# Causal attention in a fused two-layer decoder: late chain over eight heads, values apart from keys, query rounding on ScalarE

## The chip, the cores and the metric

One core of a Trainium2 chip runs the whole program. The metric is device time in microseconds, lower is better. Engines: TensorE (PE in the profile, its weight loads PEld), VectorE (DVE), ScalarE (ACT), GpSimd (POOL), and the DMA queue of SyncE (SP). Each engine works through its own instruction stream in order; semaphores tie the streams together.

## The reference

Two sequences of 512 tokens, width 128, go through six residual stages, each behind a layer norm without parameters:

```python
x = x + _L0_attn_ref(_layernorm(x), ...)      # A: linear attention, 16 heads
x = x + _L0_xattn_ref(ctx, _layernorm(x), ...)  # X: 8 heads, keys are tokens and context
x = x + _L0_ffn_ref(_layernorm(x), ...)       # F: main net + top 2 of 8 experts per sequence
x = x + _L1_attn_ref(_layernorm(x), ...)      # D: causal attention, 8 heads, one key/value head
x = x + _L1_xattn_ref(_layernorm(x), ctx, ctx, mask, ...)  # E: masked cross attention, 77 keys
x = x + _L1_ffn_ref(_layernorm(x), ...)       # M: router, 8 experts, top 2 per token
```

The causal attention, which matters here:

```python
q = (x @ Wq + bq).reshape(Bsz, Tlen, NUM_HEADS, HEAD_DIM)
kv = x @ Wkv + bkv
k, v = (kv[..., :HEAD_DIM], kv[..., HEAD_DIM:])
...
q = q + pe[None, None, :, :]
k = k + pe[None, :, :]
scores = jnp.einsum('bhqd,bkd->bhqk', q, k) * scale
scores = jnp.where(causal[None, None, :, :], scores, jnp.finfo(scores.dtype).min)
probs = jax.nn.softmax(scores, axis=-1)
attn = jnp.einsum('bhqk,bkd->bhqd', probs, v)
out = jnp.transpose(attn, (0, 2, 1, 3)).reshape(Bsz, Tlen, NUM_HEADS * HEAD_DIM)
return out @ Wo
```

## The kernel before, in words

The program is written by hand: one function per engine, and lists of items (`X_LATE`, `F_ITEMS`, `D_LATE`, `M_ITEMS`, lines 87 to 114) that `follow` walks through on every engine. An item such as `("keys", "D", 0)` calls, on each engine that has a function of this name, that engine's part of the step. So one list fixes the order of a step relative to others on five in-order streams.

Attention heads are numbered 0 to 31 in one row: 0 to 15 are stage X (8 heads for each sequence), 16 to 31 stage D (16 to 23 sequence 0, 24 to 31 sequence 1). The stages overlap. Stage F fills TensorE between X and D. While the D heads of sequence 1 run, the chain of stage E and the router of stage M for sequence 0 are worked in between (`late_chain(0)`, lines 71 to 75, 17 items placed by `D_LATE`, line 102); that of sequence 1 goes between the expert chunks (`M_ITEMS`, line 109).

A D head, `gh`, on the loop of each engine (lines 591, 798, 1221, 1661):

- TensorE: transposes of probabilities for key tiles 3 and 2 (turn 0 and 1, `d_turn`, line 1471), first scores of head gh+1 (512 keys wide, bank 4), output projection of head gh-1 (which needs uT of it), the "start" items, weighing 0, turn 2, `d_queries(gh + 2)`, second scores of gh+1 (384 wide, bank 5), weighing 1, turn 3, third scores (256), the "middle" items, weighing 2, fourth scores (128), the "end" items, weighing 3. A product of precision hi/lo takes three matmuls (`mm3`), plain fp32 two passes.
- VectorE: copy of turn 1, maximum of scores 0, start, reciprocal, `d_query` (line 1028: q_full = queries + bias + positions, then q_hi, its rounding to fp32r), maximum of scores 1, copy of turn 3, reciprocal, maximum 2, middle, maximum 3, reciprocal, end.
- ScalarE: eviction of uT of head gh-1, copy of turn 0, start, exponential 0, copy of turn 2, exponentials 1 and 2, middle, exponential 3, end.
- GpSimd: `split_w(gh + 3)` (query weights to hi and lo), start, `normalise(gh + 1, 0)` (line 480: probabilities times the reciprocal sum), `split_q(gh + 2)` (line 474: q_lo = q_full - q_hi), `normalise(gh + 1, 1)`, middle, `normalise` 2 and 3, end, `m_split` (expert weights to hi and lo).

Turn k of a head waits for `normalise` k. The scores of tiles 2 and 3 wait for exponentials 0 and 1, which free their banks. Items of the late chain: `stats` (VectorE, then a power on GpSimd), `hat` (VectorE), `turnx` (TensorE, evicted by ScalarE), `E_q`, `E_s`, `E_exp`, `E_t`, `E_o`, `E_ln`, then the same norm for M, `split` and `M_router`, `M_lang` (a chain of small VectorE instructions around an exponential), `M_best` (the same), `M_gates`, `M_b2`.

`keys` (lines 855 and 1287) for stage D: TensorE makes the keys, waits on `d_k_full` for VectorE's eviction, and makes the values; VectorE evicts, rounds and splits the keys and evicts the values.

In head 31 the slots of the scores hold the first expert chunks (`D_FILL`): `m_hidden` (line 1636) and `m_output` (line 1647). Their banks are `M_H` and `M_Y` (line 265); bank 3 also serves the late chain of sequence 0. The second `hidden` waits for the b2 addition of sequence 0. ScalarE's first gelu needs a table load behind the exponentials.

Of the kernel before, what the change touches and what calls it, by code (L numbers as in the profile page):

```python
# [7 lines left out]
P = 128  # L8
# [72 lines left out]
def chunks(first, end):  # L81
# [16 lines left out]
    ("chunk", 14), ("turnx", "D", 0), ("chunk", 15), ("split", "D", 0), ("chunk", 16), ("keys", "D", 0),  # L98
    ("chunk", 17), ("queries", 16), ("chunk", 18), ("chunk", 19), ("queries", 17), ("chunk", 20), ("chunk", 21),
    ("scores", 16, 0), ("chunk", 22), ("scores", 16, 1), ("chunk", 23), ("scores", 16, 2), ("scores", 16, 3)]  # L100
# [3 lines left out]
    19: [[("turnx", "D", 1)], [], []], 20: [[("split", "D", 1)], [], []], 21: [[("keys", "D", 1)], [], []],  # L104
    24: [[("x_add", "D", 0)], late_d[0], late_d[1]], 25: late_d[2:5], 26: late_d[5:8], 27: late_d[8:11],
    28: late_d[11:14], 29: late_d[14:17]}
D_FILL = [[("hidden", 0)], [("hidden", 1)], [("chunk", 0)], [("chunk", 1)]]

late_m, M_ITEMS = [[("x_add", "D", 1)], *late_chain(1)], [("chunk", 2)]
for n in range(3, 30):  # L110
# [12 lines left out]
def build(nc, t):  # L123

    ctx = ExitStack()
    with ctx:
# [56 lines left out]
        def tiled(ap):  # L183
            return ap.rearrange("p (n d) -> p n d", d=P)
# [79 lines left out]
        D_S, D_T, D_R, D_U, D_W_BANK = (4, 5), (6, 7), 2, 0, 1  # L264
        F_H, F_Y, M_H, M_Y = (0, 1), (2, 3), (2, 3), (4, 5)
        TR_BANK = {"A0": 0, "A1": 4, "X0": 1, "X1": 6, "F0": 6, "F1": 4, "D0": 6, "D1": 3, "E0": 3, "M0": 3,
# [348 lines left out]
        def _(act):  # L615
# [129 lines left out]
            def x_turned_hi(gh, k):  # L745
# [5 lines left out]
                a.copy(pT_hi[k][0:n, :], bank[X_T[k % 2]][0:n, :]).then_inc(pT_hi_s, 1)  # L751

            def d_turned(gh, k):
                hd = Head(gh)
                act.wait_ge(t_mm, hd.c0 + k + 1)
                act.wait_ge(v_mm, Head(gh - 1).c0 + k + 1)
                lo = hd.chunk(k) * P
                a.copy(pT[k][:, lo:S], bank[D_T[k % 2]][:, lo:S]).then_inc(pT_act, 1)
# [34 lines left out]

            do["scores"] = exp_scores
            follow(do, F_ITEMS)
            do["hidden"], do["chunk"] = m_gelu, lambda n: m_gelu(n + 2)
            act.wait_ge(ld["M_b1"], 16)
            for gh in range(HEADS, 2 * HEADS):
# [7 lines left out]
                d_turned(gh, 2)  # L806
                exp_scores(gh + 1, 1) if more else follow(do, D_FILL[1])
                exp_scores(gh + 1, 2) if more else follow(do, D_FILL[2])
                follow(do, middle)
# [11 lines left out]
        def _(dve):  # L821
# [33 lines left out]
            def keys(kind, b):  # L855
# [9 lines left out]
                else:  # L865
# [4 lines left out]
                                       ALU.subtract).then_inc(keys_ready, 1)  # L870
                if kind == "D":
                    dve.wait_ge(d_v_mm, b + 1)
                    v.tensor_tensor(values[b][:], tiled(bank[V_BANK[b]]),
                                    row("D_bv").unsqueeze(1).to_broadcast((P, NT, P)), ALU.add).then_inc(d_v_ready, 1)

# [152 lines left out]
            def d_query(gh):  # L1028
                hd = Head(gh)
                dve.wait_ge(r_mm, gh + 1)  # L1030
                dve.wait_ge(q_ready, gh - 1)
                v.scalar_tensor_tensor(q_full[hd.p][:], bank[D_R], col("D_bq", 1, hd.h), const("peT", S), ALU.add,  # L1032
                                       ALU.add).then_inc(q_first, 1)
                dve.wait_ge(q_first, gh - HEADS + 1)
                dve.wait_ge(s_mm, (gh - 1) * NT)
                v.tensor_copy(q_hi[hd.p][:], q_full[hd.p][:]).then_inc(q_hi_s, 1)

# [31 lines left out]
            def d_turned(gh, k):  # L1069
# [6 lines left out]
            do = {"stats": ln_stats_of, "hat": ln_hat_of, "split": split_z, "keys": keys, "tokens": tokens, "x_add": x_add,  # L1076
                  "F_gate": f_gate, "F_split": f_split, "F_out": f_out, "E_s": e_s_piece,
                  "E_o": e_o_piece, "E_ln": e_ln_piece, "M_router": m_router, "M_lang": m_lang, "M_best": m_best, "M_b2": m_b2}
# [142 lines left out]
            for gh in range(HEADS, 2 * HEADS):  # L1221
# [6 lines left out]
                if more:  # L1228
                    reciprocals(gh + 1, 0)
                if gh + 2 < 2 * HEADS:  # L1230
                    d_query(gh + 2)
                if more:
                    max_scores(gh + 1, 1)
                d_turned(gh, 3)
# [33 lines left out]
        def _(pe):  # L1268
# [18 lines left out]
            def keys(kind, b):  # L1287

                if kind == "D":
                    pe.wait_ge(ln_xT, ln_index("D", b) + 1)  # L1290
                    mm(bank[K_BANK[b]], D_Wkv[:, 0:P], xT[b][:, 0:S]).then_inc(d_k_mm, 1)
                    pe.wait_ge(d_k_full, b + 1)
                    for i in range(NT):
                        last = mm(tile_of(V_BANK[b], i), xT[b][:, i * P:(i + 1) * P], D_Wkv[:, P:2 * P])
                    last.then_inc(d_v_mm, 1)

# [77 lines left out]
            def m_b2(b):  # L1374

                pe.wait_ge(m_gT, b + 1)
                for i in range(NT):
# [4 lines left out]
                  "E_q": e_q_piece, "E_s": e_s_piece, "E_t": e_t_piece, "E_o": e_o_piece,  # L1382
                  "M_router": m_router, "M_gates": m_gates_piece, "M_b2": m_b2}

# [251 lines left out]
            def m_hidden(n):  # L1636
# [6 lines left out]
                if n == 1:  # L1643
                    pe.wait_ge(b2_added, 1)
                hidden(F_CHUNKS + n, M_H[n % 2], u % NE, u // NE, n % NM)

            def m_output(n):
                u = n // NM
                if n == 0:
                    pe.wait_ge(m_w2_ld, 16)  # L1650
                if n % NM == 0 and u >= 2:
                    pe.wait_ge(y_added, u - 1)
# [115 lines left out]
```

## Time and profile before

| | |
|---|---|
| median of 3 runs | 546.65 us (545.49 to 548.08) |
| the profiled execution | 544.2 us |
| its span, first to last instruction | 542.2 us |
| busy: PE, PEld, DVE, ACT, POOL | 496.1, 419.6, 313.2, 268.9, 191.7 us |
| mean granted TensorE clock | 0.984 of full |

The profile is of one execution. Busy time counts work, not semaphores or branches; matmuls are pipelined and their ends modelled. The granted clock is a share of 2.4 GHz, so 0.5 is 1.2 GHz. "Idle before, releaser" is the idle time of an engine ahead of an instruction and what ended it. Some 2 us of the execution lie outside the span.

### The profile page before, as it was taken

To read this page: it belongs to the slowest core of one execution; us is meant where nothing else is said; L and a number is where in the kernel's file an instruction comes from. 1 tells how busy PE (TensorE), PEld (TensorE's weight loads), DVE (VectorE), ACT (ScalarE), POOL (GpSimd) and SP (SyncE) were. 2 spreads that over 40 slices of the span, in tenths; PEclk is the share of its full clock that TensorE was granted. 3 is DMA by queue.
4 is the path that set the end of the run, shared out by engine and by line. 5 is a ranking of instruction groups with operands and counts; after the bars stand their busy time and mean duration, and the time that the engine had idled before them with its cause. 6 is when DMAs were issued, how large, how long until landed. Compare 5 with 4: busy or idle time off the path is not lost.

```text
span 542.2 us, 8978 instructions
## 1 busy us (share of the span) xinstructions
PE 496.1 (91%) x3156; PEld 419.6 (77%) x3156; DVE 313.2 (58%) x868; ACT 268.9 (50%) x576; POOL 191.7 (35%) x290
## 2 busy tenths in 40 slices
PE   4976898999999999998899999989889999889997
PEld 2875787888898888787687777767557888879996
DVE  5467767877778677733547676666883224541211
ACT  2123666557665666656344543445334446464442
POOL 4223333423433334512427775766644201000000
PEclk9997899999999999999999999999898999999999
DMA  8900000000000021003500000000000000000000
GB/s 245 275 1 1 0 2 0 2 1 2 0 1 2 1 46 44 0 2 88 157 1 2 21 21 21 21 0 22 19 1 0 2 1 2 0 1 21 0 2 21
DMA packets 17441, 14.17 MB, mean 26 GB/s; under 512 B 2899, under 2 KB 14325, under 8 KB 17397
## 3 DMA queue, kind: packets, MB, share of 16 engines
q1 hardware_dynamic: 17397, 13.60, 9.1%
q8 instruction: 26, 0.43, 0.3%
q14 instruction: 18, 0.15, 0.1%
HBM read 13.07 MB, written 0.52 MB: 25 GB/s over the span
## 4 chain that ended last, share of the span: by engine, by line
PE 69%; DVE 17%; issue 5%; ACT 4%; POOL 3%; DMA 1%; POOLq 0%; DVEq 0%; ACTq 0%
PE psum L1270 60%; PE psum L1433 6%; DVE neg_max L1045 3%; PE psum L1479 2%; DVE xhat L843 2%; DVE pT_lo L1066 2%; POOL rstd L439 1%; PE psum L1284 1%; DVE bn L832 1%; ACT pT_hi L751 1%; ACT probs L742 1%; DVE q_full L1032 1%; DVE z_lo L853 1%; DVE x L1253 1%; DMA x<-x_dram 1%
## 5 line engine op out<-in xcount | busy, mean ns | idle before, releaser
L485 POOL TENSOR_SCALAR probs<-probs,rdenom 128x589 f32<-128x589 f32 (+4 forms) x128 | 82.4, 647 | 151.9 <-DVE rdenom L1060 150.3
L742 ACT ACTIVATE probs<-psum,neg_max 128x592 f32<-128x592 f32 (+4 forms) x128 | 82.2, 642 | 100.9 <-DVE neg_max L1045 100.7
L1045 DVE TENSOR_REDUCE neg_max<-psum 128x1 f32<-128x592 f32 (+4 forms) x128 | 79.9, 625 | 32.8 <-PE psum L1270 32.6
L1270 PE MATMUL psum<-k_hi,q_hi 128*128 128x296 f32 (+1 forms) x192 | 70.4, 367 | 6.4 <-ACT probs L742 4.6
L1270 PEld LDWEIGHTS psum<-M_w,h_full 128*128 128x128 f32 x512 | 66.7, 191 | 5.6
L646 ACT ACTIVATE h_full<-psum,M_b 128x512 f32<-128x512 f32 x64 | 43.9, 687 | 53.4 <-PE psum L1270 52.8
L1270 PE MATMUL psum<-M_w,h_full 128*128 128x128 f32 x512 | 67.1, 275 | 0.0
L1066 DVE TENSOR_TENSOR pT_lo<-psum,pT_hi 128x512 fp32r<-128x512 f32 (+1 forms) x80 | 53.1, 680 | 24.1 <-ACT pT_hi L751 24.0
L1270 PE MATMUL psum<-z_hi,w_hi 128*128 128x512 f32 x120 | 58.3, 486 | 3.6 <-ACT probs L742 1.7
L1270 PE MATMUL psum<-k_lo,q_hi 128*128 128x296 f32 (+1 forms) x192 | 59.8, 312 | 0.0
L1270 PE MATMUL psum<-k_hi,q_lo 128*128 128x296 f32 (+1 forms) x192 | 59.7, 311 | 0.0
L751 ACT CAST pT_hi<-psum 128x512 fp32r<-128x512 f32 (+1 forms) x80 | 45.1, 584 | 11.5 <-PE psum L1433 11.5
L1270 PE MATMUL psum<-pT,values 128*128 128x128 f32 (+3 forms) x128 | 49.2, 467 | 0.4 <-DVE pT L1074 0.4
L1270 PEld LDWEIGHTS psum<-k_hi,q_hi 128*128 128x128 f32 x192 | 37.4, 195 | 15.2 <-ACT probs L742 11.5
L1253 DVE SCALAR_TENSOR_TENSOR x<-psum,gates,x 128x128 f32<-128x128 f32 x64 | 18.0, 344 | 53.6 <-PE psum L1270 53.6
L1270 PE MATMUL psum<-z_lo,w_hi 128*128 128x512 f32 x120 | 47.8, 399 | 0.5 <-DVE z_lo L853 0.5
L1270 PE MATMUL psum<-z_hi,w_lo 128*128 128x512 f32 x120 | 47.6, 397 | 0.0
L1433 PE MATMUL psum<-consts,probs 128*128 128x128 f32 (+1 forms) x320 | 46.5, 275 | 1.2 <-POOL probs L485 0.3
L1433 PEld LDWEIGHTS psum<-consts,probs 128*128 128x128 f32 (+1 forms) x320 | 38.5, 142 | 9.7 <-DVE pT_lo L1066 1.8
L1270 PEld LDWEIGHTS psum<-k_lo,q_hi 128*128 128x128 f32 x192 | 37.7, 196 | 1.1
L1270 PEld LDWEIGHTS psum<-k_hi,q_lo 128*128 128x128 f32 x192 | 37.2, 194 | 0.8
L1270 PE MATMUL psum<-pT_hi,tok_hi 128*128 128x512 f32 x64 | 26.8, 418 | 4.5 <-DVE tok_lo L879 1.4
(240 smaller groups left out, 914.4 us busy)
## 6 DMA issues: line engine op xcount, KB each, us to landing
M_w<-M_w_dram SPq DMA_DIRECT2D x8, 256.0 KB, 2.7
F_W1e<-F_W1e_dram SPq DMA_DIRECT2D x4, 256.0 KB, 3.0
F_W2e<-F_W2e_dram SPq DMA_DIRECT2D x4, 256.0 KB, 3.0
consts<-consts_dram SPq DMA_DIRECT2D x1, 524.5 KB, 5.5
x<-x_dram SPq DMA_DIRECT2D x2, 256.0 KB, 3.1
X_WqT<-X_WqT_dram SPq DMA_DIRECT2D x1, 512.0 KB, 6.9
X_WkT<-X_WkvT_dram SPq DMA_DIRECT2D x1, 512.0 KB, 8.3
X_WvT<-X_WkvT_dram SPq DMA_DIRECT2D x1, 512.0 KB, 6.8
```

Of the source, the lines that this page charges most:

```text
L439: g.tensor_tensor(rstd[:, b], var_eps[:, b], minus_half[:], ALU.pow).then_inc(ln_rstd, 1)
L485: g.tensor_scalar(probs[hd.p][:, i, 0:n], probs[hd.p][:, i, 0:n], rdenom[:, hd.p, i:i + 1], 1.0, ALU.mult, ALU.mult).then_inc(probs_ready, 1)
L646: a.activation(h_full[g % 4][:], src, func, bias=bias).then_inc(h_gelu, 1)
L742: a.activation(dst, src, ACT.Exp, bias=neg_max[:, hd.p, i:i + 1], accum_out=sums[:, hd.p, i:i + 1]).then_inc(exp_done, 1)
L751: a.copy(pT_hi[k][0:n, :], bank[X_T[k % 2]][0:n, :]).then_inc(pT_hi_s, 1)
L843: last = v.tensor_scalar(xhat[b][:, i, :], x[b][:, i, :], mv[:, b, i, 0:1], rstd[:, b, i:i + 1], ALU.subtract, ALU.mult)
L1045: v.tensor_reduce(neg_max[:, hd.p, i:i + 1], scores, axes, ALU.max, negate=True).then_inc(max_ready, 1)
L1066: v.tensor_tensor(pT_lo[k][0:n, :], bank[X_T[k % 2]][0:n, :], pT_hi[k][0:n, :], ALU.subtract).then_inc(pT_lo_s, 1)
L1253: last = v.scalar_tensor_tensor(x[b][:, i, :], bank[M_Y[u % 2]][:, i * P:(i + 1) * P], gates[b][:, i, e:e + 1], x[b][:, i, :], ALU.mult, A ...
L1270: return nc.tensor.matmul(out, lhsT, rhs, start=start, stop=stop, skip_group_check=True)
L1433: return nc.tensor.transpose(bank[X_T[k % 2]][0:n, i * P:(i + 1) * P], probs[gh % 2][:, i, k * P:k * P + n], ident)
L1479: last = nc.tensor.transpose(bank[D_T[k % 2]][:, i * P:(i + 1) * P], probs[hd.p][:, i, c * P:(c + 1) * P], ident)
```

## The change

Four edits. The late chain of sequence 0 starts at the same head, 24, and is spread to head 31 with free slots between dependent items; its last two items move to the start of `M_ITEMS`, and the expert banks and waits follow. The value product is an item of its own, one step (sequence 0) or one head (sequence 1) after the keys. VectorE takes the second maximum ahead of `d_query`. The rounding q_hi moves from VectorE to ScalarE, after exponential 1; `split_q` on GpSimd stays where it was.

```diff
-    ("chunk", 17), ("queries", 16), ("chunk", 18), ...
+    ("chunk", 17), ("values", 0), ("queries", 16), ("chunk", 18), ...
...
 D_LATE = {
...
-    24: [[("x_add", "D", 0)], late_d[0], late_d[1]], 25: late_d[2:5], 26: late_d[5:8], 27: late_d[8:11],
-    28: late_d[11:14], 29: late_d[14:17]}
+    22: [[("values", 1)], [], []],
+    24: [[("x_add", "D", 0)], late_d[0], []], 25: [late_d[1], late_d[2], []], 26: [late_d[3], late_d[4], late_d[5]],
+    27: [late_d[6], late_d[7], []], 28: [late_d[8], late_d[9], []], 29: [late_d[10], late_d[11], []],
+    30: [late_d[12], [], late_d[13]], 31: [late_d[14], [], []]}
...
-late_m, M_ITEMS = [[("x_add", "D", 1)], *late_chain(1)], [("chunk", 2)]
+late_m, M_ITEMS = [[("x_add", "D", 1)], *late_chain(1)], [*late_d[15], ("chunk", 2), *late_d[16]]
...
-        F_H, F_Y, M_H, M_Y = (0, 1), (2, 3), (2, 3), (4, 5)
+        F_H, F_Y, M_H, M_Y = (0, 1), (2, 3), (2, 5), (4, 3)
...
+            def d_query_hi(gh):
+
+                act.wait_ge(q_first, gh - HEADS + 1)
+                act.wait_ge(s_mm, (gh - 1) * NT)
+                a.copy(q_hi[gh % 2][:], q_full[gh % 2][:]).then_inc(q_hi_s, 1)
...
-            do["scores"] = exp_scores
+            do["scores"], do["queries"] = exp_scores, d_query_hi
...
                 exp_scores(gh + 1, 1) if more else follow(do, D_FILL[1])
+                if gh + 2 < 2 * HEADS:
+                    d_query_hi(gh + 2)
                 exp_scores(gh + 1, 2) if more else follow(do, D_FILL[2])
...
-                if kind == "D":
-                    dve.wait_ge(d_v_mm, b + 1)
-                    v.tensor_tensor(values[b][:], tiled(bank[V_BANK[b]]),
-                                    row("D_bv").unsqueeze(1).to_broadcast((P, NT, P)), ALU.add).then_inc(d_v_ready, 1)
+
+            def values_of(b):
+                dve.wait_ge(d_v_mm, b + 1)
+                v.tensor_tensor(values[b][:], tiled(bank[V_BANK[b]]),
+                                row("D_bv").unsqueeze(1).to_broadcast((P, NT, P)), ALU.add).then_inc(d_v_ready, 1)
...
-                dve.wait_ge(q_first, gh - HEADS + 1)
-                dve.wait_ge(s_mm, (gh - 1) * NT)
-                v.tensor_copy(q_hi[hd.p][:], q_full[hd.p][:]).then_inc(q_hi_s, 1)
...
                 if more:
                     reciprocals(gh + 1, 0)
+                    max_scores(gh + 1, 1)
                 if gh + 2 < 2 * HEADS:
                     d_query(gh + 2)
-                if more:
-                    max_scores(gh + 1, 1)
                 d_turned(gh, 3)
...
-                    pe.wait_ge(d_k_full, b + 1)
-                    for i in range(NT):
-                        last = mm(tile_of(V_BANK[b], i), xT[b][:, i * P:(i + 1) * P], D_Wkv[:, P:2 * P])
-                    last.then_inc(d_v_mm, 1)
+
+            def values_of(b):
+                pe.wait_ge(d_k_full, b + 1)
+                for i in range(NT):
+                    last = mm(tile_of(V_BANK[b], i), xT[b][:, i * P:(i + 1) * P], D_Wkv[:, P:2 * P])
+                last.then_inc(d_v_mm, 1)
...
                 if n == 1:
-                    pe.wait_ge(b2_added, 1)
+                    pe.wait_ge(exp_done, 2 * HEADS * NT)
                 hidden(F_CHUNKS + n, M_H[n % 2], u % NE, u // NE, n % NM)
...
                 if n == 0:
                     pe.wait_ge(m_w2_ld, 16)
+                if n == NM:
+                    pe.wait_ge(b2_added, 1)
```

## Rows read from the trace of the kernel before

**Rows 1.** The page, first part: busy time, share of the span, instructions.

```profile
PE 496.1 (91%) x3156; PEld 419.6 (77%) x3156; DVE 313.2 (58%) x868; ACT 268.9 (50%) x576; POOL 191.7 (35%) x290
```

**Rows 2.** Busy time by stretch: from:to, length, PE, PEld, DVE, ACT, POOL, clock, DMA.

```profile
293.10:323.10 30.00, 30.00 (x186) 22.80 (x185) 21.65 (x59) 14.88 (x46) 22.88 (x34) 1.00 0.07 19
323.10:333.30 10.20, 9.36 (x58) 6.80 (x57) 6.96 (x16) 3.66 (x12) 5.19 (x8) 1.00 0.00 0
333.30:340.60 7.30, 7.30 (x48) 5.58 (x47) 4.46 (x12) 3.62 (x12) 5.40 (x8) 1.00 0.14 38
347.90:355.80 7.90, 7.90 (x51) 6.05 (x49) 5.97 (x20) 3.55 (x11) 5.79 (x10) 1.00 0.13 35
355.80:367.20 11.40, 9.39 (x57) 7.04 (x56) 7.45 (x18) 4.63 (x15) 7.39 (x12) 1.00 0.00 0
367.20:376.60 9.40, 8.74 (x60) 7.06 (x59) 5.70 (x18) 5.24 (x21) 5.93 (x9) 1.00 0.12 31
376.60:386.90 10.30, 8.23 (x47) 5.74 (x46) 8.47 (x30) 3.71 (x12) 6.50 (x12) 0.92 0.00 1
386.90:397.80 10.90, 10.53 (x64) 8.17 (x62) 8.43 (x20) 4.04 (x13) 6.08 (x9) 0.92 0.09 26
397.80:411.50 13.70, 10.14 (x54) 6.90 (x53) 9.66 (x41) 4.14 (x15) 6.42 (x9) 0.91 0.00 0
411.50:418.60 7.10, 7.10 (x45) 5.64 (x44) 3.35 (x9) 3.74 (x12) 1.28 (x2) 0.93 0.00 0
418.60:427.30 8.70, 8.66 (x54) 6.92 (x52) 1.15 (x3) 5.12 (x9) 3.12 (x4) 1.00 0.01 2
```

**Rows 3.** Timeline of head 23: start, duration, engine, line, what [idle before, releaser].

```profile
336.36 0.34 PE L1270 MATMUL psum<-k_hi,q_hi 128*128 128x384 f32 x1
...
336.56 0.75 DVE L1032 SCALAR_TENSOR_TENSOR q_full<-psum,cols,consts 128x512 f32<-128x512 f32 x1 [0.50 <-PE psum L1270]
...
336.88 0.23 PE L1270 MATMUL psum<-causal_bf,ident_bf 128*128 128x128 bf16 x1
...
337.34 0.43 DVE L1036 CAST q_hi<-q_full 128x512 fp32r<-128x512 f32 x1
...
337.69 0.55 DVE L1045 TENSOR_REDUCE neg_max<-psum 128x1 f32<-128x384 f32 x1
...
337.85 1.27 POOL L478 TENSOR_TENSOR q_lo<-q_full,q_hi 128x512 fp32r<-128x512 f32 x1 [0.80 <-DVE q_hi L1036]
...
339.24 0.58 POOL L485 TENSOR_SCALAR probs<-probs,rdenom 128x384 f32<-128x384 f32 x1
...
340.61 0.48 PE L1270 MATMUL psum<-k_hi,q_hi 128*128 128x512 f32 x1
```

**Rows 4.** ScalarE's instructions that write uT: min, median, max duration in ns.

```profile
L766 ACT COPY uT<-psum x32: 573/586/589, 68.6 to 427.3; 128x512 f32<-128x512 f32 x32
```

**Rows 5.** Timeline where TensorE waited for a `normalise`, before head 16.

```profile
284.69 1.41 POOL L485 TENSOR_SCALAR probs<-probs,rdenom 128x512 f32<-128x512 f32 x2 [3.64 <-DVE rdenom L1060]
...
286.41 0.50 PE L1270 MATMUL psum<-k_hi,q_hi 128*128 128x512 f32 x1
```

**Rows 6.** Timeline of stage F, the value product of sequence 0.

```profile
271.11 1.16 PE L1270 MATMUL psum<-D_Wkv,xT 128*128 128x128 f32 x8 [0.85 <-DVE xhat L862]
```

**Rows 7.** Timeline of head 28: the normalisation for stage M beside GpSimd's work.

```profile
387.60 2.46 DVE L843 TENSOR_SCALAR xhat<-x,mv,rstd 128x128 f32<-128x128 f32 x4 [0.55 <-POOL rstd L439]
```

**Rows 8.** Busy time of VectorE alone, in `E_ln` and in `M_lang`.

```profile
379.00:382.10 3.10, 3.02 (x7) 1.00 0.00 0
397.90:401.40 3.50, 3.23 (x21) 1.00 0.00 0
```

**Rows 9.** Timeline of head 31: ScalarE's table load, and "hidden 2" on TensorE.

```profile
419.33 1.28 ACT L646 ACT_TABLE_LOAD   x1
...
422.33 0.48 PE L1270 MATMUL psum<-z_hi,w_hi 128*128 128x512 f32 x1
```

More of the change, by code:

```diff
@@ L98 @@
     ("chunk", 14), ("turnx", "D", 0), ("chunk", 15), ("split", "D", 0), ("chunk", 16), ("keys", "D", 0),
-    ("chunk", 17), ("queries", 16), ("chunk", 18), ("chunk", 19), ("queries", 17), ("chunk", 20), ("chunk", 21),
+    ("chunk", 17), ("values", 0), ("queries", 16), ("chunk", 18), ("chunk", 19), ("queries", 17), ("chunk", 20), ("chunk", 21),
     ("scores", 16, 0), ("chunk", 22), ("scores", 16, 1), ("chunk", 23), ("scores", 16, 2), ("scores", 16, 3)]
@@ L1076, in _ @@
             do = {"stats": ln_stats_of, "hat": ln_hat_of, "split": split_z, "keys": keys, "tokens": tokens, "x_add": x_add,
-                  "F_gate": f_gate, "F_split": f_split, "F_out": f_out, "E_s": e_s_piece,
+                  "values": values_of, "F_gate": f_gate, "F_split": f_split, "F_out": f_out, "E_s": e_s_piece,
                   "E_o": e_o_piece, "E_ln": e_ln_piece, "M_router": m_router, "M_lang": m_lang, "M_best": m_best, "M_b2": m_b2}
@@ L1382, in _ @@
                   "E_q": e_q_piece, "E_s": e_s_piece, "E_t": e_t_piece, "E_o": e_o_piece,
-                  "M_router": m_router, "M_gates": m_gates_piece, "M_b2": m_b2}
+                  "values": values_of, "M_router": m_router, "M_gates": m_gates_piece, "M_b2": m_b2}
             def queries(gh, bk):
```

## Prediction, made before the changed kernel was run

> **What bounds the kernel now.** I read the page first, then a table of busy time by stretch, then the timeline of one regular head, then the places where it stops. The page says that TensorE is busy for 496.1 of 542.2 us [rows 1], so only two things can pay: its idle time and its time at a low clock. Both have to be looked for by stage, and the change touches one: the causal attention and the end of the feed-forward before it.
>
> I call "body g" what the engines do between the eviction of the output of head g-1 and that of head g, for g = 16 to 31. [rows 2] show them: the first row is bodies 17 to 20, the second is body 21, the third body 23, the others bodies 24 to 31. Bodies 17 to 20 have TensorE busy for 30.00 of 30.00 us; body 23 for 7.30 of 7.30. Bodies 24 to 31 take 79.4 us. If each took what its TensorE work needs, they would take some 66 us: 7.3 for a regular body plus the late products. The other 13 us are the chain of the second cross attention and of the router for sequence 0. In bodies 25 to 29 TensorE is idle for 2.0, 0.7, 2.1, 0.4 and 3.6 us, and the granted clock is 0.92, 0.92 and 0.91 in bodies 27 to 29, where it fell to 1.2 GHz twice.
>
> The second thing to see is body 23 closely [rows 3]. TensorE starts the second scores of the next head (the 384-wide product, "S1") at 336.36 and the first scores of the head after the border ("S0") at 340.61: 4.25 us, all product after product. S0 comes behind the transposes of turn 1 of the next head, which need the second `normalise` on GpSimd. That one ends at 339.24 + 0.58 = 339.82; where TensorE really waited for one, S0 came 0.31 us behind its end (286.10 to 286.41, [rows 5]), so it would be in time until 340.30: 0.5 us of slack. It stands on GpSimd's queue behind `split_q` (q_lo, 337.85, 1.27 us). So TensorE bounds a regular body, with half a microsecond to the next bound.
>
> **The change, part by part.** *Second maximum ahead of the query eviction, rounding on ScalarE.* VectorE's order was q_full (0.75), q_hi (0.43), maximum (0.55); it becomes maximum, q_full, and the rounding moves to ScalarE between the second and third exponential. Step by step in body 23, from [rows 3]: S1's last product ends at 336.88 + 0.23 = 337.11. The maximum can start at 337.15, where it started at 337.69. q_full follows at 337.62 (neighbours on VectorE overlap by 0.08: q_hi's row begins at 337.34 and lasts 0.43, the maximum starts at 337.69) and ends at 338.37, where it ended at 337.31. ScalarE has never done this copy from SBUF. Its bounds are 0.43 (VectorE's own row) and 0.75 (q_full, same width, two operands); the nearest row is the eviction of the same 128x512 shape from PSUM by ScalarE itself, 586 ns [rows 4], and I take 0.59. With 0.03 for the handover it ends at 338.99. GpSimd's q_lo starts 0.08 later, as it did behind q_hi, at 339.07 instead of 337.85, and ends at 340.34. The second `normalise` stands behind it, and ends at 340.89 instead of 339.82. The maximum's gain of half a microsecond only brings the exponential forward, which TensorE was not waiting for.
>
> The Trainium skill, "VectorE: DVE Perf Modes", section on the TRN2 errata, puts a ScalarE instruction that reads SBUF some 52 cycles of 1.2 GHz above one that reads PSUM. By that the copy would be 0.63 us, an estimate, and the net gain below 0.4 us smaller; no row here has such a copy.
>
> S0 comes 0.31 us behind it, as read above, so it would start at 341.20 instead of 340.61. A body that was 7.30 becomes 7.9: **0.6 us lost per body**, in a ring that closes over one body (S1, maximum, q_full, rounding, q_lo, normalise, S0 of the next, S1), so it is paid each time. It is paid in bodies 16 to 20 and 23: 6 x 0.6 = 3.6 us. Items that VectorE does between the first and second maximum (statistics, split, x_add, some 1.2 us) end before S1 does and cost nothing; the cover is the 2 us from the first maximum to S1, and an item longer than that adds its excess to the ring.
>
> *Values apart from keys.* For sequence 0, TensorE waited 0.85 us for the key eviction before it started the value product [rows 6]; now chunk 17 stands between, and **0.8 us** go. The keys' last step is needed much later. For sequence 1, keys stay in body 21 and values move to body 22. Body 21 was 10.2 and becomes 7.9 + 1.0 (the key product) + 0.15 (keys on VectorE reach past S1) = 9.05; body 22 was 7.3, a regular one, and becomes 7.9 + 0.95 (a product of four tiles, the row of 1.16 less its overlap) = 8.85. Together 17.9 for 17.5: 0.4 lost. So up to body 23 the change costs 3.6 + 0.4 - 0.8 = 3.2 us.
>
> *The late chain.* Work on TensorE: four-tile products 0.95 each, transposes of four tiles 0.5 (body 26 held one of each and is 1.44 busier than body 23 [rows 2]). Body by body: 24, x_add at the start, statistics in the middle: 7.9. 25, xhat at the start, where it runs beside GpSimd's weight splits and takes 2.46 [rows 7], 0.3 past its cover; the transposes fit in the ring's slack: 8.2. 26, E_q and E_s: here TensorE is the longer way, 7.3 + 1.9 = 9.2. 27, E_t and E_o, 7.3 + 1.45, and a new wait: the four exponentials now stand at the end of body 26 on ScalarE, ahead of the eviction of uT, for which the projection waits. They are 1.6 us of ScalarE (5.24 against 3.62 busy, [rows 2]), 0.6 of them covered, 1.0 not: 9.75. 28, the second layer norm's three passes, 3.1 us on VectorE [rows 8] for 2 of cover: 7.9 + 1.1 = 9.0. 29, xhat again: 8.2. 30, split and router, no queries: 7.45. Behind its last exponential the language chain runs 3.5 us on VectorE [rows 8].
>
> 31, the new long wait. ScalarE's small exponential waits for that chain, and behind it in ScalarE's order stand the table load and the first gelu. The chain starts at about 418.6 of the old clock and ends at 422.0; then 0.2, the table load 1.28, gelu 0.69 give 424.2. Product "hidden 2" needs the gelu, and ran at 422.33 [rows 9]: 1.9 us late, 8.7 + 1.9 = 10.6. The gates and the b2 product go into the expert stage, 1.45 on TensorE, everything else of them beside chunks. Sum: 7.9 + 8.2 + 9.2 + 9.75 + 9.0 + 8.2 + 7.45 + 10.6 + 1.45 = 71.75. The clock: it fell to 1.2 GHz in bodies 27 and 29, which had TensorE idle for 2.1 and 3.6 us; body 25, idle for 2.0, kept 2.4 GHz [rows 2]. Body 31 would be idle for 1.9. I count one fall there. The two falls lost 0.08 x 10.3 + 0.08 x 10.9 + 0.09 x 13.7 + 0.07 x 7.1 = 3.4 us of clock, 1.7 each; part of one lies on idle time, so I take 1.5. So 73.2 for 79.4: **6.2 us gained**.
>
> *The banks* (M_H, M_Y) and the wait of the fifth output for the b2 addition cost nothing: bank 5 is free since body 30, and the addition comes a whole chunk before. If that chunk did not cover it, the addition's 0.7 us would show once.
>
> Net: 6.2 - 3.2 = 3.0 us. The profiled execution took 544.2 us and would take 541.2; it lies 2.4 us under the median of the runs, 546.65, so the forecast is **543.6 us**. About 0.5% (2.7 us) is what a measurement of this kernel can tell from no change: this forecast lies on that border.
>
> **Rivals.** (A) *The ring is not closed*: GpSimd's split is not late enough to hold the second `normalise` beyond its slack, bodies stay at 7.3, and 12 bodies (16 to 25, 28, 29) keep their 0.6. Then 3.0 + 7.2 = 10.2 us are gained: 536.4. For it: the slack of 0.5 us already covers half of the delay of 1.07, a copy at the lower bound of 0.43 takes another 0.16 off, and the handovers are read from few rows. Against it: the order on GpSimd is fixed in the code. Chance 0.2.
>
> (B) *Slower, by the clock.* Now every body has a stop of TensorE of some 0.5 us in place of none, and the granted clock falls in some of them. A fall costs up to 1.7 us, as above. Two more falls than I count eat the gain; from four on it is 6.8 - 3.0 = 3.8 us slower, 550.4. For it: both falls came where short stops stood close. Against it: bodies would still be 92% busy, and body 25, at 82%, kept its clock. Chance 0.13.
>
> (C) *The spreading does not relieve.* Each item moved to another body makes its own stop there, as it did before, so that the late bodies stay at 79.4 us and only the 3.2 us of loss remain: 549.9. For it: the items still stand in in-order queues between the head's own steps. Against it: the large stops (3.6 us in body 29) had several items in one body. Chance 0.1.
>
> **How the numbers follow.** Forecast 0.57, its own range 540 to 547, by the bounds of the copy (0.43 to 0.75: 12 bodies x 0.16, 2 us either way) and the fall counted or not; it lies a little more on the faster side of the 0.5% border, 0.30 faster and 0.27 same. A is faster, B and C slower by more than 0.5%. Faster 0.50, same 0.27, slower 0.23. The range reaches from A to C: 536 to 550.
>
> **What would show it.** Right: regular bodies of 7.9 with TensorE's weight load for the transposes waiting for GpSimd's `normalise`, and GpSimd's q_lo starting 2.7 us after S1 starts (1.5 before); no wait for `d_k_full` before chunk 17; bodies 24 to 31 at about 72 to 73; a stop of about 2 us in body 31 before the gelus, and of 1 in body 27 before the projection. Wrong: regular bodies at 7.3 (A), a granted clock under 1 in regular bodies (B), stops over 1.5 us in bodies 25 to 29 (C).

## The result, and the profile of the changed kernel

The changed kernel takes **538.7 us** (median of 4 runs, 538.13 to 539.24) where the kernel before takes 546.99 beside it (4 runs, 545.49 to 548.08): ratio 0.986, interval 0.984 to 0.988. So it is 1.4% faster, where 0.55% was forecast, and 538.7 lies below the forecast's own range of 540 to 547. It lies inside the wide one, nearer to the 536.4 of rival A than to the forecast; that rival's mechanism did not hold, as is shown below. The profiled execution took 538.13 us over a span of 536.1, against 544.2 and 542.2; its granted clock averages 0.994, against 0.984.

The page, busy time and the chain that ended last by engine:

```profile
span 536.1 us, 8979 instructions
PE 491.8 (92%) x3156; PEld 417.7 (78%) x3156; DVE 305.1 (57%) x852; ACT 278.6 (52%) x592; POOL 192.4 (36%) x290
PE 66%; DVE 14%; POOL 7%; ACT 6%; issue 4%; DMA 1%; SPq 0%; POOLq 0%; DVEq 0%; ACTq 0%
```

TensorE has the same 3156 instructions and is busy for 4.3 us less than in [rows 1]. VectorE has 16 instructions fewer and ScalarE 16 more: the roundings. But page totals can't say where 6.1 us went. The stretches of [rows 2] in the new kernel do: bodies 17 to 20, body 21, body 23, then bodies 24 to 31, with the same columns (from:to, length, PE, PEld, DVE, ACT, POOL, clock, DMA).

```profile
291.60:323.50 31.90, 30.14 (x185) 22.93 (x184) 19.21 (x55) 17.29 (x49) 22.68 (x35) 1.00 0.06 18
323.50:332.30 8.80, 8.36 (x49) 6.00 (x47) 5.66 (x14) 4.21 (x13) 5.14 (x9) 1.00 0.00 1
341.10:349.00 7.90, 7.45 (x46) 5.62 (x45) 3.98 (x11) 4.27 (x13) 5.19 (x9) 1.00 0.00 0
349.00:357.50 8.50, 7.61 (x47) 5.76 (x47) 5.45 (x19) 4.18 (x13) 5.92 (x10) 1.00 0.12 33
357.50:365.10 7.60, 7.60 (x49) 5.87 (x48) 5.94 (x14) 4.65 (x14) 6.13 (x10) 1.00 0.00 0
365.10:375.50 10.40, 10.25 (x62) 7.69 (x61) 5.49 (x15) 6.00 (x21) 7.06 (x12) 1.00 0.12 28
375.50:384.70 9.20, 8.54 (x57) 7.01 (x57) 5.42 (x18) 4.64 (x16) 5.09 (x9) 1.00 0.00 0
384.70:393.50 8.80, 7.38 (x42) 5.13 (x42) 8.04 (x24) 4.14 (x13) 7.48 (x11) 1.00 0.08 31
393.50:401.10 7.60, 7.60 (x49) 5.89 (x49) 5.68 (x15) 4.68 (x15) 5.37 (x8) 1.00 0.01 2
401.10:408.80 7.70, 7.65 (x52) 6.13 (x52) 5.10 (x15) 3.81 (x12) 3.43 (x6) 1.00 0.00 0
408.80:419.50 10.70, 9.24 (x54) 6.93 (x52) 5.75 (x31) 5.27 (x10) 3.10 (x4) 1.00 0.01 2
```

Three things are to be seen. The regular bodies are longer: 31.9 for 30.0, and 7.9 for 7.3, with TensorE busy for 7.45 of 7.90. The late bodies are shorter, 70.5 us for 79.4, and the long stops of bodies 25 and 29 (2.0 and 3.6 us) are gone. And the granted clock is 1.00 in each row, body 31 included. Bodies are taken from one eviction of uT by ScalarE to the next. (The stretch 333.3 to 340.6 that [rows 2] and [rows 3] call body 23 and head 23 is one body earlier by the kernel's own count. Both are regular ones of 7.30 us, alike instruction by instruction.)

| us | end of stage F and body 16 | 17 to 20 | 21 + 22 | 23 | 24 to 31 | behind the last uT |
|---|---|---|---|---|---|---|
| before | 53.6 | 30.0 | 17.5 | 7.3 | 79.4 | 114.9 |
| changed | 52.2 | 32.0 | 17.6 | 7.9 | 70.5 | 116.6 |

The ring closely: body 23 of the changed kernel (timeline: start, duration, engine, line, what, and in brackets the idle time before it and its releaser).

```profile
344.85 0.34 PE L1277 MATMUL psum<-k_hi,q_hi 128*128 128x384 f32 x1
345.64 0.56 DVE L1053 TENSOR_REDUCE neg_max<-psum 128x1 f32<-128x384 f32 x1 [1.09 <-PE psum L1277]
346.12 0.74 DVE L1043 SCALAR_TENSOR_TENSOR q_full<-psum,cols,consts 128x512 f32<-128x512 f32 x1
346.89 0.62 ACT L759 CAST q_hi<-q_full 128x512 fp32r<-128x512 f32 x1
347.59 1.27 POOL L480 TENSOR_TENSOR q_lo<-q_full,q_hi 128x512 fp32r<-128x512 f32 x1 [2.24 <-ACT q_hi L759]
348.84 1.04 POOL L487 TENSOR_SCALAR probs<-probs,rdenom 128x384 f32<-128x384 f32 x2
349.48 0.14 PEld L1488 LDWEIGHTS psum<-consts,probs 128*128 128x128 f32 x1 [1.00 <-POOL probs L487]
349.67 0.48 PE L1277 MATMUL psum<-k_hi,q_hi 128*128 128x512 f32 x1
```

From the start of S1: q_lo starts 2.74 us later ([rows 3]: 1.49) and S0 4.82 us later (4.25). The weight load for the transposes waits 1.00 us for GpSimd's `normalise`, a wait that [rows 3] don't have.

### The profile page after: what moved, and what is told of

Read it like the earlier page. It is cut to its first block, busy times and chain, and to the rows that moved or that the text cites. A ratio compares the mean times of both kernels' runs of the same rounds, so it can differ in the third digit from the quotient of the medians.

```text
span 536.1 us, 8979 instructions
## 1 busy us (share of the span) xinstructions
PE 491.8 (92%) x3156; PEld 417.7 (78%) x3156; DVE 305.1 (57%) x852; ACT 278.6 (52%) x592; POOL 192.4 (36%) x290
## 4 chain that ended last, share of the span: by engine, by line
PE 66%; DVE 14%; POOL 7%; ACT 6%; issue 4%; DMA 1%; SPq 0%; POOLq 0%; DVEq 0%; ACTq 0%
PE psum L1277 57%; PE psum L1442 6%; POOL q_lo L480 3%; DVE neg_max L1053 3%; PE psum L1488 2%; DVE pT_lo L1074 2%; POOL probs L487 2%; DVE xhat L853 2%; ACT q_hi L759 1%; PE psum L1291 1%; ACT pT_hi L753 1%; DMA A_wqkvT<-A_wqkvT_dram 1%; ACT probs L744 1%; DVE bn L842 1%; POOL rstd L441 1%
## 5 line engine op out<-in xcount | busy, mean ns | idle before, releaser
L1277 PE MATMUL psum<-pT,values 128*128 128x128 f32 (+3 forms) x128 | 47.6, 454 | 0.8 <-DVE pT L1082 0.8
L1488 PEld LDWEIGHTS psum<-consts,probs 128*128 128x128 f32 x160 | 19.4, 141 | 18.2 <-POOL probs L487 12.7
```

The source lines that it names most:

```text
L1277: return nc.tensor.matmul(out, lhsT, rhs, start=start, stop=stop, skip_group_check=True)
L1488: last = nc.tensor.transpose(bank[D_T[k % 2]][:, i * P:(i + 1) * P], probs[hd.p][:, i, c * P:(c + 1) * P], ident)
```

## The experiments

The theory: the ring through GpSimd's split costs what the regular bodies lost, the spread chain gives the gain, and the value product gives a little. Rivals: the query edits cost nothing (A), clock falls decide (B), spreading does not relieve (C). "Bodies" are measured as in the table above; each ratio is to the kernel before on the same chip.

**The parts of the change, each alone.** First the late chain: its table, `M_ITEMS`, the banks and their waits, and nothing else.

```diff
-    24: [..., late_d[0], late_d[1]], 25: late_d[2:5], ... 29: late_d[14:17]}
+    24: [..., late_d[0], []], 25: [late_d[1], late_d[2], []], ... 31: [late_d[14], [], []]}
```

> The kernel before with the late chain of sequence 0 spread as in the change (banks and waits with it), nothing else. If the spreading is what pays (my theory): bodies 24 to 31 at 67 to 70 us in place of 79.4, tail 1.5 to 1.7 longer, regular bodies 7.3, ratio to before 0.980 to 0.985, the granted clock 1.0 in bodies 25 to 30. If the spreading pays only together with the lighter VectorE queue (rival): bodies 24 to 31 at 73 or more, ratio 0.990 or above.

Measured: 535.71 us, ratio 0.980 (0.974 to 0.986), span 534.3: no slower than the whole change, and by the span 1.8 us faster. Bodies 17 to 23 are as before; bodies 24 to 31 take 69.2 us instead of 79.4, with no fall of the clock in them. Rival C is out, and so is the one that the spreading pays only together with a lighter VectorE.

Only the two query edits:

```diff
+                    max_scores(gh + 1, 1)
                 if gh + 2 < 2 * HEADS:
                     d_query(gh + 2)
-                if more:
-                    max_scores(gh + 1, 1)
...
-                v.tensor_copy(q_hi[hd.p][:], q_full[hd.p][:]).then_inc(q_hi_s, 1)
+                a.copy(q_hi[gh % 2][:], q_full[gh % 2][:]).then_inc(q_hi_s, 1)
```

> The kernel before with the second maximum ahead of the query eviction and the rounding on ScalarE, nothing else. Ring theory: bodies 17, 18, 20, 22 and 23 at 7.9 in place of 7.3, TensorE waiting for GpSimd's second normalise ahead of turn 1; in all +3 to +6 us, ratio 1.005 to 1.011. Rival, that the lighter VectorE queue pays back in the crowded bodies 25 to 29: those 2 to 4 us shorter together, ratio 0.997 to 1.003.

Measured: 547.63 us, ratio 1.002 (0.999 to 1.005), under the 1.005 that the ring theory asked for; the profiled execution has a span 2.9 us longer than that of the kernel before (545.1 for 542.2). Regular bodies are 7.9 us: bodies 17 to 20 take 32.0, body 23 takes 7.9. Rival A is out. But bodies 24 to 31 take 79.8 instead of 79.4: in the late bodies of this kernel the query edits cost 0.4 us in all. Bodies 21 and 22 cost 1.1 more (18.6 for 17.5), and the end of stage F with body 16 0.2 less. The medians show less of the loss than the two profiles do; what the executions that were only timed did in each stage is not known.

Only the value product on its own:

```diff
-    ("chunk", 17), ("queries", 16), ("chunk", 18), ...
+    ("chunk", 17), ("values", 0), ("queries", 16), ("chunk", 18), ...
...
+    22: [[("values", 1)], [], []],
```

> The kernel before with the value products apart from the keys, nothing else. Theory: the wait of 0.85 us in stage F goes, bodies 21 and 22 together 17.0 to 17.5, ratio 0.997 to 0.999. Rival, that it only moves the wait: ratio 1.000.

Measured: 543.79 us, ratio 0.993 (0.990 to 0.996), a gain of some 3 us where the term was 0.8. In its profile, bodies 21 and 22 take 17.0 instead of 17.5, and bodies 24 to 31 are as before (79.5). In stage F the clock fell, at 266.8, but that was over before the keys. From the start of the key product to the first scores of head 16 this execution takes 11.04 us, where the kernel before takes 12.14: **1.1 us**. With the 0.4 of bodies 21 and 22 that is 1.5, and the interval begins at 2.4. A part of the rest is the clock of the other side. The ten executions of this kernel have mean clocks of 0.984 to 0.987; the 19 of the kernel before on this chip have 0.975 to 0.991, and the seven of them with 0.984 to 0.987 have a median of 546.01, which leaves 2.2 us. What made the last 0.7 stays open.

The whole change without its query edits:

```diff
+                v.tensor_copy(q_hi[hd.p][:], q_full[hd.p][:]).then_inc(q_hi_s, 1)
-                    max_scores(gh + 1, 1)
                 if gh + 2 < 2 * HEADS:
                     d_query(gh + 2)
+                if more:
+                    max_scores(gh + 1, 1)
...
-                if gh + 2 < 2 * HEADS:
-                    d_query_hi(gh + 2)
```

> The changed kernel with VectorE's old order and the rounding back on VectorE: chain and values alone. Ring theory: regular bodies 7.3, some 5 us faster than the changed kernel, 532 to 535 us, ratio to before 0.974 to 0.979. Rival, that the ring is paid only in regular bodies and the late ones profit from the lighter VectorE: 537 to 539 us, ratio 0.982 to 0.987.

Measured: 536.15 us (533.96 to 537.71), ratio 0.981 (0.976 to 0.986), span 531.9: by the median between the 532 to 535 of the theory and the 537 to 539 of its rival. The profiled execution, with which the stages are compared here, was the fastest of the four. Its bodies 17 to 20 and its body 23:

```profile
291.85:321.84 29.99, 29.99 (x186) 22.77 (x185) 21.67 (x59) 14.87 (x46) 22.88 (x34) 1.00 0.07 19
338.88:346.17 7.29, 7.29 (x47) 5.58 (x46) 4.46 (x12) 3.62 (x11) 5.20 (x8) 1.00 0.00 0
```

The first row is that of [rows 2] again, TensorE busy throughout. So the query edits cost the change 536.1 - 531.9 = 4.2 us of span between the profiled executions (the medians are 2.6 apart): 3.1 in bodies 17 to 23, 1.3 in bodies 24 to 31, and 0.2 back in body 16. Against chain_only, whose stage F and body 16 took 53.8 us, this one took 52.4. Of these 1.4 us, 0.3 lie ahead of the keys, where chain_only's TensorE stopped 1.86 us for the normalised rows and this one's 1.58; from the key product to the first scores it is 12.13 against 11.03, and that is the value edit's 1.1 again, where the prediction had 0.8. Bodies 24 to 31 are the same 69.2 in both. The medians of four, 535.71 and 536.15, do not show the value edit at all: each set of four spreads over some 4 us.

**What in the ring costs.** The rounding back on VectorE, with the maximum still ahead:

```diff
+                v.tensor_copy(q_hi[hd.p][:], q_full[hd.p][:]).then_inc(q_hi_s, 1)
...
-                if gh + 2 < 2 * HEADS:
-                    d_query_hi(gh + 2)
```

> The changed kernel with the rounding back on VectorE, behind q_full; the maximum stays ahead. Ring theory: q_full 1.06 us later than in the kernel before but no slower copy behind it, so q_lo starts 2.5 us after the second scores and a regular body is 7.7 (7.9 in the changed kernel). Rival, that VectorE's load is what makes 7.9: more than 7.9.

Measured: 536.82 us, ratio 0.984 (0.980 to 0.988); regular bodies 7.7. The rounding starts at the same 2.05 us behind S1 and lasts 0.43 instead of 0.62, and the ring is shorter by just that.

The other edit undone: the query eviction ahead of the second maximum again, the rounding left on ScalarE behind the second exponential.

```diff
-                    max_scores(gh + 1, 1)
                 if gh + 2 < 2 * HEADS:
                     d_query(gh + 2)
+                if more:
+                    max_scores(gh + 1, 1)
```

> The changed kernel with the query eviction ahead of the second maximum again; the rounding stays on ScalarE, behind exponential 1. Ring theory: the rounding now waits for the exponential instead of for q_full and still ends near 339.1 on the clock of body 23, so regular bodies stay at 7.9 to 8.0. Rival, that the order on VectorE alone makes the loss: 7.3 to 7.5.

Measured: 540.93 us, ratio 0.992 (0.990 to 0.995), slower than the whole change; body 23 takes 7.8. q_full starts 0.20 us behind S1, as before, but q_hi still starts at 2.02: it stands in ScalarE's order behind the second exponential, and that waits for the maximum, which now comes later. So the two edits are not two prices that add. Either alone holds the rounding back to some 2.05 us behind S1, and undoing one leaves the other.

The second `normalise` ahead of the split on GpSimd:

```diff
                     normalise(gh + 1, 0)
+                    normalise(gh + 1, 1)
                 if gh + 2 < 2 * HEADS:
                     split_q(gh + 2)
-                if more:
-                    normalise(gh + 1, 1)
```

> The changed kernel with GpSimd's second normalise ahead of the query split. Ring theory: turn 1 no longer waits, but the split ends 0.6 us later, and the first scores of the next body wait for it: regular bodies 7.6 to 7.7, TensorE waiting for q_lo instead of for the normalise. Rival, that the place on GpSimd's queue is all: 7.3.

Measured: 537.73 us, ratio 0.986 (0.982 to 0.991); regular bodies 7.8, which is 0.1 gained and less than was expected (7.6 to 7.7). `normalise` now starts 2.78 us behind S1 instead of 3.99, but q_lo moves behind it, to 3.33, and TensorE needs both. Its waits for that tile between 299 and 322 us, in bodies 17 to 20 (who <- releaser: total us, times, longest):

```profile
PE psum L1276 <- POOL q_lo L480: 1.0, 3, 0.3
```

The queue's order only chose which of the two came last. Neither can start early: in body 23 of this kernel q_hi is ready 2.67 us behind S1, and the reciprocal that `normalise` waits for 2.68, as VectorE makes it behind q_full and a copy. The two instructions take 1.27 + 0.59 us one behind the other, in either order, and TensorE needs both. So this kernel shows that the place on GpSimd's queue is not the cause; that the late q_hi is, the next one shows.

**A better version.** If the late q_hi is the cause, the rounding on ScalarE should be harmless ahead of the second exponential, with VectorE's old order: ScalarE is free there while VectorE takes the maximum. From the kernel old_order:

```diff
+                if gh + 2 < 2 * HEADS:
+                    d_query_hi(gh + 2)
                 exp_scores(gh + 1, 1) if more else follow(do, D_FILL[1])
-                if gh + 2 < 2 * HEADS:
-                    d_query_hi(gh + 2)
```

> The changed kernel with the old order on VectorE and ScalarE's rounding ahead of exponential 1 instead of behind it. Ring theory: q_lo starts 1.5 to 1.7 us after the second scores as in the kernel before, regular bodies 7.3, and with VectorE 0.43 us lighter per body 533 to 536 us, at or under the kernel with both on VectorE (536.15). Rival, that a rounding on ScalarE costs wherever it stands: 7.6 or more per body, 537 us or more.

Measured: **532.29 us**, the median of four executions; three took 531.39 to 532.62, and the fourth 985.63, at a clock of 1.0 and for a reason that nothing here shows. Without that one the ratio is 0.975 (0.969 to 0.980): faster than both kernels, and under the 533 to 536 that was expected. Nothing that was tried is clearly faster. The timeline of body 23, and its busy times in bodies 17 to 20:

```profile
342.87 0.62 ACT L759 CAST q_hi<-q_full 128x512 fp32r<-128x512 f32 x1 [1.00 <-DVE q_full L1043]
343.40 0.58 ACT L744 ACTIVATE probs<-psum,neg_max 128x384 f32<-128x384 f32 x1
343.57 1.27 POOL L480 TENSOR_TENSOR q_lo<-q_full,q_hi 128x512 fp32r<-128x512 f32 x1 [1.18 <-ACT q_hi L759]
344.83 0.59 POOL L487 TENSOR_SCALAR probs<-probs,rdenom 128x384 f32<-128x384 f32 x1
```

```profile
292.90:322.30 29.40, 29.40 (x187) 23.19 (x185) 19.99 (x55) 17.29 (x50) 22.87 (x34) 1.00 0.07 20
```

q_hi starts 0.99 us behind S1, and TensorE is again busy without a gap. Bodies 17 to 20 take 29.4 us, body 23 takes 7.20: less than the 30.0 and 7.30 of the kernel before, where TensorE was busy throughout too. So "busy throughout" had still hidden 0.1 to 0.2 us a body. In body 23 the 0.1 lies at the fourth scores: up to them TensorE's products start at the same distance from the start of the body as before, and from their second product on they are 0.10 earlier. The fourth scores wait for exponential 1, which now starts 1.51 us behind S1 instead of 1.92. That this is the cause is likely, and was not tested by itself.

On top of it, two late stops: the four exponentials of the cross attention (`E_exp`) moved from the end of body 26 to the start of body 27, and the last weight split of stage M moved forward on GpSimd, so that it would not meet the language chain in body 31.

```diff
-    26: [late_d[3], late_d[4], late_d[5]], 27: [late_d[6], late_d[7], []],
+    26: [late_d[3], late_d[4], []], 27: [late_d[5] + late_d[6], late_d[7], []],
...
+                if gh == 2 * HEADS - 2:
+                    m_split(gh - HEADS)
                 follow(do, start)
```

> early_round with two more edits: the four exponentials of the cross attention move from the end of body 26 to the start of body 27, behind the uT eviction, and GpSimd's weight split of body 30 moves from its end to its start, away from the language chain. Theory: the wait of the projection in body 27 (0.7 to 1.0 us) falls to 0.3, the chain on VectorE loses 0.8 us of waiting for GpSimd and the stop in body 31 with it: bodies 26 and 27 together 17.5 to 17.9 (18.4 in early_round), body 31 at 9.8 to 10.0 (10.7), 530.5 to 531.5 us. Rival, that the exponentials now hold up exponential 0 and the scores behind it: bodies 26 and 27 at 18.4 or more.

Measured: 532.37 us (530.47 to 535.11), ratio 0.973 (0.968 to 0.979), no different from early_round. Its four executions fall apart by the clock: 530.47 and 530.70 at a mean clock of 0.997, inside the expected range, and 534.03 and 535.11 at 0.987 and 0.986; the profile is of one of the latter. Bodies 26 and 27 gave what was expected, 17.8 together for 18.4. Body 31 did not: 12.5 instead of 9.8 to 10, with the clock at 1.2 GHz for 3.4 us from 409.2. A fall of this length costs 1.6 us in stage F (below), and 12.5 less that is no shorter than the 10.7 of early_round. The split only moved its collision. One small instruction of the router, m_rl, takes 0.17 us for sequence 1, where nothing stands beside it. Here it is beside GpSimd's instruction (first fence, this kernel), and in the changed kernel (second):

```profile
403.82 1.27 POOL L497 TENSOR_TENSOR w_lo<-M_w,w_hi 128x512 fp32r<-128x512 f32 x1
403.91 1.21 DVE L995 SCALAR_TENSOR_TENSOR m_rl<-m_ew,m_lg 128x16 f32<-128x16 f32 x1
```

```profile
409.77 1.04 POOL L491 TENSOR_TENSOR w_hi<-M_w,consts 128x512 fp32r<-128x512 f32 x1
409.86 0.98 DVE L992 SCALAR_TENSOR_TENSOR m_rl<-m_ew,m_lg 128x16 f32<-128x16 f32 x1
```

**How much of the difference is the clock.** Both kernels were run again unchanged, the kernel before twice, to see which parts of a body repeat and which don't.

> The changed kernel itself on the same chip as the others. Theory: 538 to 540 us, no fall of the clock between 300 us and the end of the attention, bodies as in its first profile. Rival on the 2 us by which the medians fell more than the profiled executions: falls of the clock in some executions only; then this profile or its runs show clocks that differ while the bodies agree.

Measured: 538.75 us, ratio 0.986 (0.981 to 0.990). Its profile has every body as in the table, and again no fall of the clock between the prologue and the end.

> The kernel before itself. If the gain beyond the profiles' 6.1 us is the clock: an execution slower than 545.5 us shows more than two falls between 230 and 430 us, and the rest of its bodies as before. If not: the same two falls, and the time lies elsewhere.

Measured: 548.54 us in its profiled execution, span 546.5, clock 0.978. Three of its stretches (the end of stage F with body 16, then bodies 28 and 30, by its own evictions of uT):

```profile
239.80:295.80 56.00, 50.80 (x326) 43.54 (x325) 26.45 (x68) 25.02 (x47) 17.83 (x23) 0.97 0.21 60
390.00:400.60 10.60, 10.24 (x64) 8.13 (x62) 8.28 (x19) 4.05 (x13) 5.77 (x9) 0.95 0.08 26
414.70:423.00 8.30, 8.30 (x45) 6.59 (x43) 3.33 (x9) 3.67 (x12) 1.28 (x2) 0.78 0.00 0
```

The clock column differs from the first profile of the same kernel: 0.97 in stage F, where that one had no fall and took 53.6 us, and 0.78 in body 30 (the third row, 8.3 us), where [rows 2] have 0.93 and 7.1 us. The last of the late falls lasts 6.8 us instead of 3.4. Every body without a fall is the same to 0.1 us.

> The kernel before once more, for another draw of the same: as for before_again.

Measured: 549.31 us, span 547.3, clock 0.978: the same again, with falls at 268.9, 388.3 and 412.2, the last one of 6.8 us. So the first profile, from which the prediction worked, was a quick execution of this kernel: 544.2 us, against medians of 545.5 to 547.0.

In stage F the clock is not all that differs. The first profile (first two rows) and this one (last two), at the scaling of the second expert's weights on VectorE and at TensorE's transposes for stage D:

```profile
258.97 0.47 DVE L901 TENSOR_SCALAR F_W2e<-F_W2e,f_g 128x512 f32<-128x512 f32 x1
265.54 0.66 PE L1284 MATMUL psum<-consts,xhat 128*128 128x128 f32 x4 [1.65 <-DVE xhat L843]
260.28 1.37 DVE L901 TENSOR_SCALAR F_W2e<-F_W2e,f_g 128x512 f32<-128x512 f32 x1 [0.79 <-DMA F_b2e<-F_b2e_dram]
267.43 0.66 PE L1284 MATMUL psum<-consts,xhat 128*128 128x128 f32 x4 [2.90 <-DVE xhat L843]
```

Here VectorE waits for a load that came later, and then runs beside GpSimd's weight split, 1.37 us instead of 0.47; the normalised rows follow later, and TensorE stops for 2.90 us instead of 1.65. Counted from the eviction of head 15, the transposes start 1.25 us later than in the first profile (0.87 in before_again). From the transposes to the key product it is 5.29 us instead of 3.70, in both: 1.6 us is the price of that fall of 3.4 us. The long stop does not decide the fall: short_stops stopped for 2.88 us at this place and kept its clock, early_round for 1.85 and lost it.

## Why the prediction missed its size

The direction held, and so did the ring and the gain by spreading as mechanisms; the gain was 8.3 us by the medians and 6.1 by the profiled executions, where 3.0 were forecast. Losses were counted that did not come, above all a fall of the clock, one gain was taken too small, and the base was a quick execution.

- **The fall of the clock counted in body 31 failed** (+1.5). Body 31 is idle for 1.46 us and reads 1.00 in the rows above, in both profiles of the changed kernel, and nowhere between the prologue and the end does the clock fall. This was carried over from bodies 27 and 29 by their idle time alone, though body 25, idle for 2.0 us, had kept its clock. The price itself held for a fall of 3.4 us, 1.6 measured; its length did not, for two other executions of the kernel before had one of 6.8.
- **The ring was sized rightly per body and counted in too many.** 0.6 us a body: 7.86 for 7.30 in body 23. Bodies 17 to 20 lost 2.0 where the sum had 2.4 (30.0 to 32.0), bodies 21 and 22 together 0.1 where it had 0.4, and body 16 nothing where it had 0.6. From the first scores of head 16 to the end of body 16 it is even 11.4 us with the rounding on ScalarE and 11.7 without the query edits, in every profile. Against old_query, the query edits cost 0.4 to 0.6 us in each of bodies 17 to 20, 22 to 24, 26 and 27, nothing in bodies 21 and 31, 0.1 to 0.3 in 25, 29 and 30, and body 28, where VectorE has most to do, is 0.8 shorter with them (8.85 for 9.63). In all that is 4.2 us, where twelve bodies at 0.6 make 7.2.
- **The value wait was under-sized**: 0.8 for 1.1 us. The idle row of [rows 6] begins where the modelled end of the key product lies. The kernel before, key product and first scores of head 16 (12.14 us apart):

```profile
269.24 1.02 PE L1270 MATMUL psum<-xT,D_Wkv 128*128 128x512 f32 x2
281.38 0.48 PE L1270 MATMUL psum<-k_hi,q_hi 128*128 128x512 f32 x1
```

The changed kernel (11.03 us), with what stands behind its key product:

```profile
269.16 1.02 PE L1277 MATMUL psum<-xT,D_Wkv 128*128 128x512 f32 x2
269.62 0.80 PE L1277 MATMUL psum<-z_hi,w_hi 128*128 128x512 f32 x1
270.26 0.39 PE L1277 MATMUL psum<-z_lo,w_hi 128*128 128x512 f32 x1
271.61 1.06 PE L1277 MATMUL psum<-D_Wkv,xT 128*128 128x128 f32 x8
280.19 0.48 PE L1277 MATMUL psum<-k_hi,q_hi 128*128 128x512 f32 x1
```

The next product starts 0.46 us behind the key product, whose row says 1.02, and its own successor 0.64 us behind it, where such a product has 0.32 elsewhere (272.02 to 272.34 in the kernel before). So the key product held TensorE for some 0.78 us, a quarter of a microsecond less than its row; 0.85 + 0.25 is the 1.1 measured.
- **The copy on ScalarE** was taken as 0.59 us from the eviction's row [rows 4]. It takes 0.62:

```profile
L759 ACT CAST q_hi<-q_full x16: 617/618/620, 274.2 to 398.7; 128x512 fp32r<-128x512 f32 x16
```

The Trainium skill, "VectorE: DVE Perf Modes", section on the TRN2 errata, sets a SBUF source some 52 cycles above a PSUM source, which gave an estimate of 0.63; the trace agrees within 0.02 us. Measured, the copy is 0.033 us above the eviction (0.618 for 0.585), and that is also what the 0.59 used was short of.
- **The late bodies.** Predicted without the fall: 70.3; measured 70.5. Body by body: 7.9, 8.2, 9.2, 9.75, 9.0, 8.2, 7.45, 10.6 forecast for 8.5, 7.6, 10.4, 9.2, 8.8, 7.6, 7.7, 10.7. That the sum hit is luck in part, by misses of both signs. Body 26 took 1.2 more than forecast; without the four exponentials at its end it took 8.9 (short_stops) for 10.1 (early_round). Both named waits are there. In body 27 the exponentials ahead of the eviction of uT make TensorE wait 0.70 us (1.0 forecast); in body 31 ScalarE waits 2.68 us for VectorE's language chain, then loads its table, and "hidden 2" waits 0.64 us. Another 0.77 us of that body was not in the forecast: TensorE waits for VectorE's copy of the transposed probabilities, which stands behind the same language chain (timeline, bodies 27 and 31):

```profile
375.55 0.56 ACT L774 COPY uT<-psum 128x512 f32<-128x512 f32 x1
376.16 0.60 PE L1277 MATMUL psum<-D_Wo,uT 128*128 128x128 f32 x3 [0.70 <-ACT uT L774]
...
412.05 0.17 DVE L1003 TENSOR_TENSOR m_d<-m_max 128x4 f32<-128x4 f32 x1
412.25 0.20 ACT L687 ACTIVATE m_e<-m_d 128x4 f32<-128x4 f32 x1 [2.68 <-DVE m_d L1003]
412.47 1.28 ACT L648 ACT_TABLE_LOAD   x1
...
412.73 0.70 PE L1277 MATMUL psum<-pT,values 128*128 128x256 f32 x2 [0.77 <-DVE pT L1082]
...
414.51 0.50 PE L1277 MATMUL psum<-z_hi,w_hi 128*128 128x512 f32 x1 [0.64 <-ACT h_full L648]
```

- **The expert stage** took 1.7 us more behind the last uT, where 1.45 were counted.

The terms against the profiled executions: stage F and body 16 gave 1.4 (0.2 forecast), 1.1 by the value edit and 0.3 by the query edits, bodies 17 to 23 cost 2.6 (3.4), the late bodies gave 8.9 (7.6 with the fall, 9.1 without it), the expert stage cost 1.7 (1.45). Together 1.4 - 2.6 + 8.9 - 1.7 = 6.0 of the 6.1. The other 2.2 us between 6.1 and 8.3 are most likely the base: two further executions of the kernel before took 2.4 and 2.8 us more in stage F and body 16, 1.6 of it by the fall of the clock and 0.9 and 1.3 by the late load, and 1.6 more in bodies 24 to 31, by the longer fall. In which stages the executions that were only timed lost theirs was not seen; their mean clocks, in the last batch, were 0.984 to 0.994 (one 0.978) for the kernel before and 0.989 to 0.997 for the changed one. What makes the fall in stage F stays open: it also came in the profiles of values_only and early_round, the one without the spread chain and the other with it, and not in the two of the changed kernel. The late falls did go with the spreading: of the profiled executions with the spread chain, only short_stops had one, in its body 31 of 12.5 us.

Rival A fell with body 23 at 7.9, B with the clock of 1.00 in every regular body, and C with 69.2 us for the late bodies of chain_only.

## What to carry to other kernels

When a step is delayed in an in-order queue, follow it around its ring to the step that starts the next round, and price it body by body: 0.6 us was right for a regular body, and twelve such bodies were not. Some of the others paid little, and one gained. Handing an operation to another engine is decided by where it stands in that engine's order, more than by which engine is the faster: with VectorE's order the same, the same 0.62 us copy made body 23 7.8 us long behind the second exponential and 7.2 ahead of it. Before forecasting a difference of half a per cent, compare the profiled execution's own time with the median, and look at each fall of the clock in it as a thing that another execution may have longer, or not at all.

## What the runs showed that was not expected

- **The clock falls of one kernel are not a constant of it.** Three profiles of the same kernel before: falls of 3.4 us at 385.2 and 409.1; and twice one of 3.4 at about 388, one of 6.8 at about 412, and one of 3.4 in stage F. Nor is the landing of a load: the one for the second expert came later in both, and cost 0.9 and 1.3 us. The product counts and the bodies without a fall are the same.
- **Idle time behind an fp32 product was less than the wait**, since it begins at a modelled end: 0.85 us in the row for 1.1 us gained.
- **A tiny VectorE instruction can take as long as GpSimd's whole one.** m_rl, 128x16, with both inputs in SBUF, takes 0.17 us alone and 0.98 and 1.21 us beside GpSimd instructions of 1.04 and 1.27 that had started 0.09 before; it ends 0.03 us behind them both times. It did the same in the kernel before (0.98 at 399.0). The Trainium skill, "SBUF — State Buffer", section on who interferes with whom, says that a VectorE instruction with two SBUF inputs contends with a GpSimd instruction that reads SBUF, and that issue order decides who blocks. The traces agree with both: GpSimd started first, and m_rl ended with it.
